# A new order of a unit's work in a cross-attention and feed-forward kernel, with a joint maximum over two banks

## The chip, the cores and the metric

The kernel runs on one core of a Trainium2 chip. The metric is the device time of one launch in microseconds (us), from start to end on that core. Shorter is better. In what follows PE or the tensor engine does matmuls and transposes, ACT is ScalarE, DVE is VectorE, POOL is GpSimd, and SP issues most of the loads and stores.

## What is computed

There are 4 batches of 256 queries (width 128) and 512 context rows (width 96). Each batch goes through layer norm, cross-attention with 16 heads of 64, and a feed-forward layer of which only the first expert counts, since the routing weights are overwritten with one for expert 0.

```python
q, k, v = layernorm(x) @ Wq, ctx @ Wk, ctx @ Wv        # 16 heads of 64
sim = einsum('bhid,bhjd->bhij', q, k) * 64 ** -0.5
attn = softmax(sim, axis=-1)
x = x + einsum('bhij,bhjd->bhid', attn, v) @ Wo + bo
t = layernorm(x)
y = t + relu(t @ w1[0] + b1[0]) @ w2[0] + b2[0]
x = x + layernorm(y) * gamma + beta
```

All inputs and the output are float32.

## The kernel before, in words

The work is cut into 32 units. A unit u is one pair of heads p of one batch b (u = 8 b + p). Its scores are four tiles of 128 queries by 512 keys, numbered 0 to 3: tiles 0 and 1 are the two heads of the first 128 queries, tiles 2 and 3 those of the second. Each tile has a PSUM bank of its own (`score_bank`). For every unit, q and k are projected, and split in a high and a low half (`q_hi`, `q_lo`, `k_hi`, `k_lo`) so that three fast passes give the accuracy of float32. A row maximum goes to DVE (`row_max`), the exponential with its row sum to ACT (`exp_tile`), the reciprocal of the sum to DVE (`row_rden`), the scaling of the tile to POOL (`norm`). The tensor engine then transposes the scaled tiles (`transpose_probs`, half of each into bank `ptr_lo` and half into `ptr_hi`), ACT and DVE copy these two banks out (`keep_transposed`), and the transposed tiles are multiplied with the values (`times_values`).

The units overlap. The loop over u on each engine is written out by hand, and semaphores tie them together; nothing is moved by a scheduler. Slot u of the tensor engine's loop holds the first transposes of u (tiles 0, 1), the scores of u+1, the second transposes of u (tiles 2, 3), a piece of the values of a later batch (`value_piece`), the projection of k for u+2, the product with the values of u-1, and the projection of q for u+2. The other engines' loops treat the tiles of u+1 in slot u. There are eight PSUM banks, all in use: four for scores, two for transposes (k's projection goes into `ptr_hi` behind them), `proj_bank` and `pv_bank`.

In the slots of batches 1 to 3 the previous batch's rest is done between: the output projection of its two tiles in slots p = 1 and 2 (`OUT_SLOTS`), the second layer norm (`norm2`) at the end of slot 3, the hidden layer in 4 and 5 (`HID_SLOTS`), the second layer in 6 (`Y_SLOT`), and the last layer norm on POOL in 7 (`finish_rows`, `store_rows`). In the first slots POOL also splits weights and context (`split`, `split_ctx`) and normalizes the rows of the other batches (`other_rows`). A tail of its own ends the last unit. A plain slot is one with nothing added.

## Time and profile before

| what | before |
|---|---|
| median of three runs | 293.56 us (291.53, 293.56, 293.64) |
| the profiled execution | 291.48 us, its span 289.7 us |
| PE busy | 261.1 us (90%) |
| DVE busy | 207.8 us (72%) |
| ACT busy | 183.5 us (63%) |
| POOL busy | 175.6 us (61%) |
| POOL waited for DVE's reciprocals | 83.2 us in all |
| mean granted clock of TensorE | 0.986 of full |

Busy time counts overlapping records as one stretch, and matmuls are pipelined, so 90% does not say that the tensor engine is the only limit. The chain of waits, followed back from the last instruction, is what ended last at each step. For one unit it is more telling to lay the timelines of the engines side by side, since the same pattern comes again every unit.

### The profile page before, as it was taken

Reading aid. Unit: us, or ns where it says so; the run is one execution under the profiler, and the core shown is the slowest. Engines: PE = TensorE matmul, PEld = TensorE weight load, DVE = VectorE, ACT = ScalarE, POOL = GpSimd, SP = SyncE. Lnnn points to the kernel's source line nnn. Section 1 sums busy time; section 2 is a strip of 40 time slices with the busy share of each in tenths; the row PEclk is TensorE's granted clock in tenths of the full one; section 3 lists DMA queues with packets and bytes.
Section 4 is the critical chain, followed back from the end, with each engine's and each line's share of the span. In section 5 each row is a group of like instructions: output and inputs, shape, how many; then the busy total and the mean of one; then the engine's idle time right before and its main releaser. Section 6 shows DMA issues by size and latency. Waiting matters only on the chain.

```text
span 289.7 us, 6401 instructions
## 1 busy us (share of the span) xinstructions
PE 261.1 (90%) x2472; PEld 184.3 (64%) x2472; DVE 207.8 (72%) x501; ACT 183.5 (63%) x447; POOL 175.6 (61%) x209
## 2 busy tenths in 40 slices
PE   0876989999999997999999998999999999889984
PEld 0655656666666775666766775666766776566763
DVE  2667687887777668777777668777777668777434
ACT  3476666777777556687477567677477567677221
POOL 2469698885555457544595566545495655654742
PEclk9997799999999999999999999999999999999998
DMA  6920000000000000000000000000000000000000
GB/s 188 280 76 2 2 0 2 2 1 2 0 2 0 2 3 1 0 2 2 0 20 0 2 2 1 2 1 2 0 2 18 2 3 1 0 2 3 0 20 18
DMA packets 5582, 4.87 MB, mean 17 GB/s; under 512 B 496, under 2 KB 4592, under 8 KB 5552
## 3 DMA queue, kind: packets, MB, share of 16 engines
q1 hardware_dynamic: 5440, 4.26, 5.5%
q8 instruction: 20, 0.33, 0.5%
q10 hardware_dynamic: 112, 0.20, 0.3%
q14 instruction: 10, 0.08, 0.1%
HBM read 3.93 MB, written 0.52 MB: 15 GB/s over the span
## 4 chain that ended last, share of the span: by engine, by line
PE 67%; ACT 14%; DVE 11%; POOL 4%; DMA 2%; issue 1%; POOLq 0%; DVEq 0%
PE score_bank L654 15%; PE pv_bank L679 11%; ACT probs L360 7%; PE ptr_lo L666 7%; PE proj_bank L615 6%; PE ptr_hi L615 4%; PE pv_bank L685 4%; PE proj_bank L616 3%; PE proj_bank L617 3%; ACT values L356 3%; ACT k_hi L352 3%; DVE negmax L478 3%; PE ptr_hi L617 2%; PE ptr_hi L616 2%; PE pv_bank L700 2%; DVE q_lo L468 2%
## 5 line engine op out<-in xcount | busy, mean ns | idle before, releaser
L230 POOL TENSOR_TENSOR probs<-probs,rden 128x512 f32<-128x512 f32 x128 | 130.4, 1041 | 83.2 <-DVE rden L483 83.2
L360 ACT ACTIVATE probs<-score_bank,negmax 128x512 f32<-128x512 f32 x128 | 87.7, 692 | 37.3 <-DVE negmax L478 36.9
L478 DVE TENSOR_REDUCE negmax<-score_bank 128x1 f32<-128x512 f32 x128 | 84.1, 678 | 7.3 <-PE score_bank L654 7.1
L366 ACT ACTIVATE probsT<-ptr_lo 128x512 f32<-128x512 f32 x63 | 37.4, 593 | 37.6 <-PE ptr_lo L666 37.6
L679 PE MATMUL pv_bank<-probsT,values 128*64 128x256 f32 x496 | 60.4, 385 | 0.0
L487 DVE COPY probsT<-ptr_hi 128x512 f32<-128x512 f32 x63 | 43.1, 683 | 8.5 <-PE ptr_hi L666 8.5
L666 PEld LDWEIGHTS ptr_lo<-ident,probs 64*128 64x128 f32 x504 | 38.8, 141 | 15.6 <-issue 6.1
L679 PEld LDWEIGHTS pv_bank<-probsT,values 128*64 128x64 f32 x496 | 32.9, 136 | 23.6 <-issue 10.0
L666 PE MATMUL ptr_lo<-ident,probs 64*128 64x64 f32 x504 | 43.7, 228 | 4.2 <-ACT values L356 2.1
L666 PE MATMUL ptr_hi<-ident,probs 64*128 64x64 f32 x504 | 43.9, 228 | 0.0
L666 PEld LDWEIGHTS ptr_hi<-ident,probs 64*128 64x128 f32 x504 | 38.7, 141 | 0.4
L483 DVE RECIPROCAL rden<-den 128x1 f32<-128x1 f32 x128 | 20.5, 161 | 24.1 <-ACT probs L360 16.9
L654 PE MATMUL score_bank<-k_hi,q_hi 64*128 64x512 f32 x128 | 28.9, 446 | 8.2 <-DVE q_lo L468 8.2
L360 ACT ACTIVATION_READ_ACCUMULATOR probs<-score_bank,negmax 128x1 f32 x128 | 26.7, 208 | 0.0
L654 PE MATMUL score_bank<-k_hi,q_lo 64*128 64x512 f32 x128 | 25.9, 399 | 0.0
L654 PE MATMUL score_bank<-k_lo,q_hi 64*128 64x512 f32 x128 | 25.8, 397 | 0.0
L459 DVE TENSOR_TENSOR k_lo<-ptr_hi,k_hi 128x512 fp32r<-128x512 f32 x30 | 20.8, 692 | 5.4 <-ACT k_hi L352 3.4
L352 ACT ACTIVATE k_hi<-ptr_hi 128x512 fp32r<-128x512 f32 x30 | 18.0, 599 | 10.0 <-PE ptr_hi L617 10.0
L654 PEld LDWEIGHTS score_bank<-k_hi,q_hi 64*128 64x128 f32 x128 | 12.5, 190 | 11.6 <-DVE q_lo L468 10.2
L203 POOL TENSOR_TENSOR ve<-mv,eps 128x1 f32<-128x1 f32 (+2 forms) x15 | 3.3, 218 | 24.8 <-DVE mv L445 20.0
L356 ACT ACTIVATE values<-proj_bank 128x512 f32<-128x512 f32 x29 | 17.2, 593 | 0.1
L468 DVE SCALAR_TENSOR_TENSOR q_lo<-proj_bank,q_hi 128x256 fp32r<-128x256 f32 x30 | 12.6, 421 | 5.7 <-ACT q_hi L348 5.7
(173 smaller groups left out, 385.5 us busy)
## 6 DMA issues: line engine op xcount, KB each, us to landing
ctx_sb<-in_ctxT SPq DMA_DIRECT2D x1, 576.0 KB, 8.2
wq_sb<-in_Wq SPq DMA_DIRECT2D x2, 256.0 KB, 6.3
wo_sb<-in_Wo SPq DMA_DIRECT2D x1, 512.0 KB, 8.5
w_sb<-in_w SPq DMA_DIRECT2D x2, 256.0 KB, 7.7
wk_sb<-in_Wk SPq DMA_DIRECT2D x2, 192.0 KB, 5.9
wv_sb<-in_Wv SPq DMA_DIRECT2D x2, 192.0 KB, 5.4
x_sb<-in_x SPq DMA_DIRECT2D x1, 384.0 KB, 6.6
out<-out_sb SPq DMA_DIRECT2D x3, 128.0 KB, 1.8
```

What stands on the lines that cost most here:

```text
L230: nc.gpsimd.tensor_tensor(probs[:, u % 2, i, :], probs[:, u % 2, i, :], rden[:, u % 2, i:i + 1].to_broadcast([P, NK]), ALU.mult).then_inc( ...
L352: nc.scalar.activation(k_hi[:, u % 2, :], src[:, :], ACT.Copy).then_inc(k_hi_made, 1)
L356: nc.scalar.activation(values[:, kt, cols(half, HALF)], src[:, :], ACT.Copy).then_inc(v_kept, 1)
L360: nc.scalar.activation(probs[:, u % 2, i, :], score_bank[i][:, :], ACT.Exp, bias=negmax[:, u % 2, i:i + 1], accum_out=den[:, u % 2, i:i + ...
L366: nc.scalar.activation(probsT[:, u % 2, :, :, cols(2 * qt, DH)], src[:, :].rearrange("k (h t q) -> k h t q", h=2, t=KT), ACT.Copy).then_in ...
L459: nc.vector.tensor_tensor(lo, full, hi.bitcast(F32), ALU.subtract).then_inc(s_made, 1)
L478: nc.vector.tensor_reduce(negmax[:, u % 2, i:i + 1], score_bank[i][:, :], AX_X, ALU.max, negate=True).then_inc(maxed, 1)
L487: nc.vector.tensor_copy(probsT[:, u % 2, :, :, cols(2 * qt + 1, DH)], src[:, :].rearrange("k (h t q) -> k h t q", h=2, t=KT)).then_inc(hi_ ...
L615: nc.tensor.matmul(dst, w_hi, m_hi, start=True, stop=False)
L654: ins = nc.tensor.matmul(score_bank[2 * qt + h][:, :], qq[r, s, q], kk[r, s, :], start=(term == 0), stop=(term == 2))
L666: ins = nc.tensor.transpose(dst[:, cols(h * KT + kt, DH)], probs[r, u % 2, 2 * qt + h, cols(kt, P)], ident[r, r])
L679: ins = nc.tensor.matmul(pv_bank[cols(h, DH), 0:NQ], values[:, kt, c:c + DH], probsT[:, u % 2, h, kt, :], start=(kt == 0), stop=(kt == KT ...
```

## The change

The order of the work within a slot is written anew on PE, ACT and DVE, and the banks are dealt out differently.

- On PE, slot u now holds: first transposes of u, scores of u+1, second transposes of u, the product with the values of u-1, the work of the previous batch (into `ptr_hi`), q for u+2 (into `ptr_lo`), k for u+3 (into `proj_bank`), and a piece of values (into `pv_bank`). `k_hi` and `k_lo` have three places instead of two.
- The maxima of tiles 2 and 3 are one DVE instruction over two neighbouring banks (`second_max`), and the reciprocals are taken for two tiles at a time.
- The copy of the attention output (`keep_attn`) moves from DVE to ACT.
- On ACT, the copy of q comes before the exponential of tile 3 instead of behind it, and the copy of k before the exponential of tile 0.
- On DVE, k's low half comes before the reciprocals and the joint maximum. The residual, the finish of y and the x transposes' low half come in the same slot as their matmuls, in front of q's low half. `norm2` moves between the second copy of transposes and k's low half.
- On POOL, the splits and `other_rows` come in later slots. At the start four matmuls on a tile of ones run on PE, whose result is overwritten.

ScalarE's instructions of one plain slot before (`probsT` is the copy of transposes, `probs` an exponential):

```order
L366 ACTIVATE probsT<-ptr_lo 128x8x64
L360 ACTIVATE probs,den<-score_bank,negmax 128x512
L366 ACTIVATE probsT<-ptr_lo 128x8x64
L360 ACTIVATE probs,den<-score_bank,negmax 128x512
L352 ACTIVATE k_hi<-ptr_hi 128x512
L356 ACTIVATE values<-proj_bank 128x512
L360 ACTIVATE probs,den<-score_bank,negmax 128x512 x2
L348 ACTIVATE q_hi<-proj_bank 128x256
```

and those of a plain slot now:

```order
L362 ACTIVATE values<-pv_bank 128x512
L372 ACTIVATE probsT<-ptr_lo 128x8x64
L358 ACTIVATE k_hi<-proj_bank 128x512
L366 ACTIVATE probs,den<-score_banks,negmax 128x512
L372 ACTIVATE probsT<-ptr_lo 128x8x64
L366 ACTIVATE probs,den<-score_banks,negmax 128x512
L378 ACTIVATE attnT<-pv_bank 128x256
L366 ACTIVATE probs,den<-score_banks,negmax 128x512
L354 ACTIVATE q_hi<-ptr_lo 128x256
L366 ACTIVATE probs,den<-score_banks,negmax 128x512
```

The copy of values and of k stand at the front, the copy of the attention output has come in, and q's copy stands between the last two exponentials.

VectorE's instructions of one plain slot before (`negmax` is a maximum, `rden` a reciprocal, `probsT` the copy of transposes):

```order
L487 COPY probsT<-ptr_hi 128x8x64
L478 TENSOR_REDUCE negmax<-score_bank 128x1 x2
L487 COPY probsT<-ptr_hi 128x8x64
L483 RECIPROCAL rden<-den 128x1
L478 TENSOR_REDUCE negmax<-score_bank 128x1
L483 RECIPROCAL rden<-den 128x1
L478 TENSOR_REDUCE negmax<-score_bank 128x1
L459 TENSOR_TENSOR k_lo<-ptr_hi,k_hi 128x512
L483 RECIPROCAL rden<-den 128x1
L493 COPY attnT<-pv_bank 128x256
L483 RECIPROCAL rden<-den 128x1
L468 SCALAR_TENSOR_TENSOR q_lo<-proj_bank,q_hi 128x256
```

and now:

```order
L510 COPY probsT<-ptr_hi 128x8x64
L494 TENSOR_REDUCE negmax<-score_banks 128x1 x2
L510 COPY probsT<-ptr_hi 128x8x64
L475 TENSOR_TENSOR k_lo<-proj_bank,k_hi 128x512
L506 RECIPROCAL rden<-den 128x2
L500 TENSOR_REDUCE negmax<-score_banks 128x2
L484 SCALAR_TENSOR_TENSOR q_lo<-ptr_lo,q_hi 128x256
L506 RECIPROCAL rden<-den 128x2
```

Four reciprocals became two and four maxima three; k's low half went from behind all maxima to before the first reciprocal, and the last reciprocal behind q's low half.

The diff, cut to its core (helpers whose bank alone changes are left out):

```diff
-        score_bank = [bank(f"score_bank{i}") for i in range(4)]
+        score_banks = ctx.enter_context(nc.psum_tensor("score_banks", [P, 4, NK], F32))
+        score_bank = [score_banks[:, i, :] for i in range(4)]
...
-        OUT_SLOTS, HID_SLOTS, Y_SLOT = (1, 2), (4, 5), 6
-        XT_SLOTS = {3: 1, 4: 2}
+        OUT_SLOTS, TT_SLOT, HID_SLOTS, Y_SLOT = (1, 2), 3, (4, 5), 6
+        XT_SLOTS = {4: 1, 5: 2}
 
         def y_bank(fb):
 
-            return proj_bank if fb == LAST - 1 else pv_bank
+            return proj_bank if fb == LAST - 1 else ptr_hi
...
@@ -290,15 +296,18 @@
                     pool.wait_ge(ld_wk[1], 16)
                     split(wk_hi[:, upper], wk_lo[:, upper], wk_sb[:, upper], wk_rest, 0)
                 if u == 1:
+                    pool.wait_ge(ld_wq[1], 16)
+                    split(wq_hi[:, upper], wq_lo[:, upper], wq_sb[:, upper], wq_rest, 0)
+                if u == 2:
                     split_ctx(1)
-                if u == 2:
+                if u == 3:
                     other_rows()
-                if u == 3:
+                if u == 6:
                     split_ctx(2)
-                if u == 4:
+                if u == 7:
+                    x_and_bias()
+                if u == 10:
                     split_ctx(3)
-                if u == 5:
-                    x_and_bias()
                 if fb >= 0 and p == 2:
                     rstd2(fb, 0)
                 if fb >= 0 and p == 3:
@@ -311,9 +320,6 @@
                 if u + 1 < UNITS:
                     norm(u + 1, 0)
                     norm(u + 1, 1)
-                if u == 0:
-                    pool.wait_ge(ld_wq[1], 16)
-                    split(wq_hi[:, upper], wq_lo[:, upper], wq_sb[:, upper], wq_rest, 0)
                 if fb >= 0 and p == 7:
...
+            keep_k_hi(2)
 
             for u in range(UNITS):
                 b, p = divmod(u, PAIRS)
                 fb = b - 1
                 more = u + 1 < UNITS
-
-                if u - 1 in XT_SLOTS:
-                    keep_xT_hi(XT_SLOTS[u - 1])
+                if u > 0 and has_piece(u - 1):
+                    _, half, kt = piece_of(u - 1)
+                    keep_values(pieces_before(u - 1), half, kt)
+                if not more:
+                    keep_attn(u - 1)
                 keep_transposed(u, 0)
-                if fb >= 0 and p - 1 in HID_SLOTS:
-                    keep_hidden(fb, p - 1 - HID_SLOTS[0])
+                if 0 < u and u + 2 < UNITS:
+                    keep_k_hi(u + 2)
                 if more:
                     exp_tile(u + 1, 0)
                 keep_transposed(u, 1, ptr_lo if more else score_bank[2])
                 if more:
                     exp_tile(u + 1, 1)
-                if u + 2 < UNITS:
-                    keep_k_hi(u + 2)
-                if fb >= 0 and p == HID_SLOTS[0]:
+                    if u > 0:
+                        keep_attn(u - 1)
+                    exp_tile(u + 1, 2)
+
+                if u in XT_SLOTS:
+                    keep_xT_hi(XT_SLOTS[u])
+                if fb >= 0 and p == TT_SLOT:
                     keep_tT(fb)
-                if has_piece(u):
-                    _, half, kt = piece_of(u)
-                    keep_values(pieces_before(u), half, kt)
-                if more:
-                    exp_tile(u + 1, 2)
-                    exp_tile(u + 1, 3)
+                if fb >= 0 and p in HID_SLOTS:
+                    keep_hidden(fb, p - HID_SLOTS[0])
                 if u + 2 < UNITS:
                     keep_q_hi(u + 2)
+                if more:
+                    exp_tile(u + 1, 3)
...
+            def second_max(u):
+
+                dve.wait_ge(scored, 4 * u + 4)
+                nc.vector.tensor_reduce(negmax[:, u % 2, 2:4], score_banks[:, 2:4, :], AX_X, ALU.max,
+                                        negate=True).then_inc(maxed, 2)
+
+            def row_rden(u, qt):
+                i = 2 * qt
+                dve.wait_ge(exped, 4 * u + i + 2)
+                nc.vector.reciprocal(rden[:, u % 2, i:i + 2], den[:, u % 2, i:i + 2]).then_inc(rden_made, 2)
...
+            nc.vector.memset(ones[:, :], 1.0).then_inc(ones_made, 1)
...
+            second_max(0)
+            row_rden(0, 0)
+            row_rden(0, 1)
+            keep_k_lo(2)
...
                 keep_transposed(u, 0)
                 if more:
                     row_max(u + 1, 0)
                     row_max(u + 1, 1)
                 keep_transposed(u, 1, ptr_hi if more else score_bank[3])
+                if fb >= 0 and p == TT_SLOT:
+                    norm2(fb, 0)
+                    norm2(fb, 1)
+                if 0 < u and u + 2 < UNITS:
+                    keep_k_lo(u + 2)
                 if more:
                     row_rden(u + 1, 0)
-                    row_max(u + 1, 2)
-                    row_rden(u + 1, 1)
-                    row_max(u + 1, 3)
-                if u + 2 < UNITS:
-                    keep_k_lo(u + 2)
-                if more:
-                    row_rden(u + 1, 2)
-                if u > 0 and more:
-                    keep_attn(u - 1)
-                if more:
-                    row_rden(u + 1, 3)
-                if fb >= 0 and p - 2 == OUT_SLOTS[0]:
-                    norm2(fb, 0)
-                    norm2(fb, 1)
-                if u in (0, 1):
+                    second_max(u + 1)
+
+                if u in XT_SLOTS:
+                    keep_xT_lo(XT_SLOTS[u])
+                if fb >= 0 and p in OUT_SLOTS:
+                    residual(fb, p - OUT_SLOTS[0], ptr_hi)
+                if fb >= 0 and p == Y_SLOT:
+                    finish_y(fb)
+                if u in (1, 2):
                     dve.wait_ge(ld_x1, 16)
-                    stats1(TT + 3 * u, TT + 3 * u + 3)
+                    stats1(TT + 3 * u - 3, TT + 3 * u)
                 if u + 2 < UNITS:
                     keep_q_lo(u + 2)
+                if more:
+                    row_rden(u + 1, 1)
...
+
+            pe.wait_ge(ones_made, 1)
+            for _ in range(4):
+                nc.tensor.matmul(score_bank[3][:, :], ones[:, 0:P], ones[:, :], start=True, stop=True)
...
+            pe.wait_ge(v_kept, 1)
+            project_k(2)
 
             for u in range(UNITS - 1):
...
                 else:
-                    pe.wait_ge(lo_kept, 2 * u)
+
+                    pe.wait_ge(q_lo_made, min(u + 2, UNITS))
+
                     pe.wait_ge(hi_kept, 2 * u)
-                if u > 0:
-
-                    pe.wait_ge(k_lo_made, u + 2)
...
                 transpose_probs(u, 0)
                 scores(u + 1)
                 pe.wait_ge(lo_kept, 2 * u + 1)
                 pe.wait_ge(hi_kept, 2 * u + 1)
                 transpose_probs(u, 1)
-                if has_piece(u):
-                    vb, half, kt = piece_of(u)
-                    if u == 1:
-                        pe.wait_ge(wv_rest, 2)
-                    if half == 0:
-                        pe.wait_ge(ctx_rest, 2 * vb)
-
-                    pe.wait_ge(q_lo_made, u + 2)
-                    value_piece(vb, half, kt)
+                if u > 0:
+
+                    pe.wait_ge(attn_kept, u - 1)
+                    pe.wait_ge(v_kept, pieces_before(u))
+                    times_values(u - 1)
+                pe.wait_ge(hi_kept, 2 * u + 2)
+                if u in XT_SLOTS:
+                    transpose_x(XT_SLOTS[u])
+                if fb >= 0 and p in OUT_SLOTS:
+                    pe.wait_ge(ld_wo, 16)
+                    out_project(fb, p - OUT_SLOTS[0], ptr_hi, range(PAIRS))
+                if fb >= 0 and p == TT_SLOT:
+                    transpose_t(fb, ptr_hi)
+                if fb >= 0 and p in HID_SLOTS:
+                    hidden(fb, p - HID_SLOTS[0])
+                if fb >= 0 and p == Y_SLOT:
+                    second_layer(fb, y_bank(fb))
                 if u + 2 < UNITS:
-                    if u + 2 == 4:
-                        pe.wait_ge(wk_rest, 2)
-                    if u + 2 in (PAIRS, 2 * PAIRS, 3 * PAIRS):
-                        pe.wait_ge(ctx_rest, 2 * ((u + 2) // PAIRS))
-                    pe.wait_ge(hi_kept, 2 * u + 2)
-                    project_k(u + 2, ptr_hi)
-                if fb >= 0 and p == HID_SLOTS[0]:
                     pe.wait_ge(lo_kept, 2 * u + 2)
-                    transpose_t(fb, ptr_lo)
...
                     if u + 2 == 4:
                         pe.wait_ge(wq_rest, 2)
                     if u + 2 == PAIRS:
                         pe.wait_ge(xT_lo_made, 3)
-                    project_q(u + 2)
-                if u > 0:
-                    pe.wait_ge(attn_kept, u)
-                if u in XT_SLOTS:
-                    transpose_x(XT_SLOTS[u])
...
+                    project_q(u + 2, ptr_lo)
+                if u + 3 < UNITS:
+
+                    pe.wait_ge(k_lo_made, u + 3)
+                    if u + 3 == 4:
+                        pe.wait_ge(wk_rest, 2)
+                    if u + 3 in (PAIRS, 2 * PAIRS, 3 * PAIRS):
+                        pe.wait_ge(ctx_rest, 2 * ((u + 3) // PAIRS))
+                    project_k(u + 3)
+                if has_piece(u):
+                    vb, half, kt = piece_of(u)
+                    if u == 0:
+                        pe.wait_ge(wv_rest, 2)
+                        pe.wait_ge(v_kept, 4)
+                    else:
+                        pe.wait_ge(attn_kept, u)
+                    if half == 0:
+                        pe.wait_ge(ctx_rest, 2 * vb)
+                    value_piece(vb, half, kt, pv_bank)
...
+            pe.wait_ge(attn_kept, u - 1)
             times_values(u - 1)
```

## Rows read from the trace of the kernel before

**Rows 1.** Chain of waits, one plain unit: start us, us, engine, what, line.

```profile
86.72 1.34 ACT probs L360 x4
...
88.47 0.43 DVE q_lo L468
```

**Rows 2.** Stretches: bounds, length, busy us of each engine (instructions), clock, DMA.

```profile
12.69:81.64 68.95, 61.94 (x579) 42.73 (x579) 52.53 (x129) 48.54 (x119) 51.60 (x51) 0.95 0.07 17
26.00:32.00 6.00, 5.42 (x43) 4.24 (x41) 3.98 (x14) 2.48 (x6) 4.99 (x6) 0.50 0.01 3
81.64:147.75 66.11, 63.96 (x611) 44.56 (x612) 49.82 (x118) 44.42 (x110) 37.48 (x44) 1.00 0.01 1
213.91:263.39 49.48, 46.96 (x453) 32.95 (x455) 37.02 (x86) 32.31 (x80) 30.18 (x36) 1.00 0.01 4
```

**Rows 3.** Timeline of ScalarE, a plain unit: start us, us, engine, line, operation.

```profile
84.06 0.59 ACT L366 ACTIVATE probsT<-ptr_lo 128x512 f32<-128x512 f32 x1
84.54 0.69 ACT L360 ACTIVATE probs<-score_bank,negmax 128x512 f32<-128x512 f32 x1
...
87.27 0.70 ACT L360 ACTIVATE probs<-score_bank,negmax 128x512 f32<-128x512 f32 x1
...
88.06 0.38 ACT L348 ACTIVATE q_hi<-proj_bank 128x256 fp32r<-128x256 f32 x1
```

**Rows 4.** Timeline of VectorE, the same unit.

```profile
83.89 0.69 DVE L487 COPY probsT<-ptr_hi 128x512 f32<-128x512 f32 x1
84.49 0.15 DVE L483 RECIPROCAL rden<-den 128x1 f32<-128x1 f32 x1
84.56 0.67 DVE L478 TENSOR_REDUCE negmax<-score_bank 128x1 f32<-128x512 f32 x1
...
88.09 0.16 DVE L483 RECIPROCAL rden<-den 128x1 f32<-128x1 f32 x1
```

**Rows 5.** Timeline of GpSimd, the head and the same plain unit.

```profile
17.24 4.04 POOL L230 TENSOR_TENSOR probs<-probs,rden 128x512 f32<-128x512 f32 x4 [6.56 <-DVE rden L483]
...
37.20 0.21 POOL L203 TENSOR_TENSOR ve<-mv,eps 128x6 f32<-128x6 f32 x1
...
41.86 4.04 POOL L230 TENSOR_TENSOR probs<-probs,rden 128x512 f32<-128x512 f32 x4
...
84.73 2.04 POOL L230 TENSOR_TENSOR probs<-probs,rden 128x512 f32<-128x512 f32 x2 [2.34 <-DVE rden L483]
87.66 2.04 POOL L230 TENSOR_TENSOR probs<-probs,rden 128x512 f32<-128x512 f32 x2 [0.89 <-DVE rden L483]
```

**Rows 6.** Timeline of TensorE, the same unit and two with other work.

```profile
83.16 0.21 PE L666 MATMUL ptr_lo<-ident,probs 64*128 64x64 f32 x1
...
85.52 1.95 PE L679 MATMUL pv_bank<-probsT,values 128*64 128x256 f32 x16
87.40 0.38 PE L615 MATMUL proj_bank<-xnT_hi,wq_hi 128*128 128x256 f32 x1
...
90.44 0.21 PE L666 MATMUL ptr_lo<-ident,probs 64*128 64x64 f32 x1
...
104.09 2.05 PE L685 MATMUL pv_bank<-wo_sb,attnT 128*128 128x128 f32 x16
106.07 0.27 PE L666 MATMUL ptr_lo<-ident,probs 64*128 64x64 f32 x1
...
108.06 0.21 PE L666 MATMUL ptr_lo<-ident,probs 64*128 64x64 f32 x1
```

**Rows 7.** Timeline of ScalarE, after the transposes at 106.07.

```profile
106.82 0.60 ACT L366 ACTIVATE probsT<-ptr_lo 128x512 f32<-128x512 f32 x1 [2.29 <-PE ptr_lo L666]
```

**Rows 8.** Timeline of VectorE, scalings of t, beside GpSimd's work and alone.

```profile
113.08 1.61 DVE L455 TENSOR_SCALAR t_sb<-x,mv,rs 128x128 f32<-128x128 f32 x2
...
279.37 0.35 DVE L455 TENSOR_SCALAR t_sb<-x,mv,rs 128x128 f32<-128x128 f32 x1 [0.94 <-POOL rs L205]
```

**Rows 9.** Timeline of ScalarE, hidden layer.

```profile
123.95 0.83 ACT L378 ACTIVATE hid<-pv_bank,b_sb 128x256 f32<-128x256 f32 x2
```

More of the change, by code:

```diff
@@ L76, in xattn_ffn_kernel @@
         ident = sb("ident", [P, P])
+        ones = sb("ones", [P, 512])
         xn = sb("xn", [P, NT, D])
@@ L546, in _ @@
                 more = u + 1 < UNITS
-                if fb >= 0 and p - 1 in OUT_SLOTS:
-                    residual(fb, p - 1 - OUT_SLOTS[0], pv_bank)
-                if u - 1 in XT_SLOTS:
-                    keep_xT_lo(XT_SLOTS[u - 1])
-                if fb >= 0 and p == Y_SLOT + 1:
-                    finish_y(fb)
-                if not more:
-                    keep_attn(u - 1)
                 keep_transposed(u, 0)
@@ L622, in transpose_x @@
                 for t in range(lo, hi):
-                    ins = nc.tensor.transpose(pv_bank[:, cols(t - lo, P)], xn[:, t, :], ident[:, :])
+                    ins = nc.tensor.transpose(xT_bank(g)[:, cols(t - lo, P)], xn[:, t, :], ident[:, :])
                 ins.then_inc(xT_done, 1)
@@ L699, in hidden @@
                 for j in range(2):
-                    ins = nc.tensor.matmul(pv_bank[:, cols(j, NQ)], w1_sb[:, cols(2 * k + j, P)], tT[:, :],
+                    ins = nc.tensor.matmul(ptr_hi[:, cols(j, NQ)], w1_sb[:, cols(2 * k + j, P)], tT[:, :],
                                            start=True, stop=True)
```

94 lines of the change are left out of this document (36 added, 58 removed).

## The prediction, made before the changed kernel ran

> **What bounds the kernel now.** I read the chain of waits first, then the stretches between units, then the timelines of one plain unit engine by engine. A unit is one pair of heads of one batch; there are 32, and the tensor engine runs them in slots: slot u holds transposes of u, scores of u+1, the second transposes of u, and products. In a plain unit the chain runs through ScalarE: the last two exponentials (1.34 us with their sums), the high half of q, then its low half on VectorE (0.43), which the scores wait for [rows 1]. So the scores wait for q, and q's copy on ScalarE stands behind all four exponentials. Eight units of a batch in the steady part take 66.1 us, six more take 49.5, and the first nine 69.0 [rows 2]; the engine's busy share in the eight is 97%, but that counts overlapping ends. A second chain lies close behind: GpSimd scales the third and fourth tile at 87.66 and ends at 89.70 [rows 5]. The second transposes of one plain unit start at 83.16 and of the next, which need this scaling, at 90.44 [rows 6]: a plain unit is 7.3. Today this chain has 0.7 us to spare. The question is what the new order does to it.
>
> **The loop in the new order.** I call the start of the second transposes 0 and follow to the start of the next second transposes. Each hop is a distance between two starts.
> - Transposes to copy out of the bank: 106.07 to 106.82, 0.75 [rows 6, 7].
> - ScalarE: that copy 0.48, then the second exponential, then 0.81 to the reciprocal (87.27 to 88.09, rounded down) [rows 3, 4]: the reciprocal of the first two tiles at 2.04. On VectorE the copy (0.60) and the low half of k, as long, end at 1.95, so ScalarE decides by a hair.
> - Reciprocal to the joint maximum 0.07 [rows 4].
> - The joint maximum is in no row. One maximum of 512 columns is 0.67; a VectorE pass over 256 columns is 0.43 and one over 512 is 0.69 [rows 1, 4], so 512 further columns cost 0.52: 1.2. Bounds: 1.04 (columns alone, 4 x 0.26) and 1.34 (two records). I take 1.2, nearest to how single passes scale, and 0.04 to hand over: third exponential at 3.35.
> - An exponential's record is 0.69 and what follows starts with its end [rows 3]: 0.68, copy of q at 4.03. It has 256 columns and a record of 0.38 against 0.59, whose start-to-start is 0.48: 0.27. Fourth exponential at 4.30.
> - 0.81 to the reciprocal, 5.11; 0.24 to GpSimd (84.49 to 84.73) [rows 4, 5], 5.35; two scalings 2.04 [rows 5], 7.39; hand-over 0.1 (an estimate; those above are 0.04 to 0.06, GpSimd's is slower): **7.5**.
>
> So a plain unit goes from 7.3 to 7.5. The scores wait less: the copy of q is no longer behind the fourth exponential, so the first transposes may start at about 4.9. But the third scaling now starts at 5.35 instead of 4.5 (87.66 less 83.16), since the maximum of the third tile comes only with the fourth, behind one reciprocal, which waits for the second exponential. The wait for q is replaced by a wait for GpSimd. That is the heart of the forecast. The instructions saved on VectorE (32 maxima and 64 reciprocals) are off any other path: that engine is busy only 75% of the eight units.
>
> **Units with other work.** Tensor work of a plain unit: transposes plus scores 1.99 (106.07 to 108.06), products with the values 1.88 (85.52 to 87.40) [rows 6], and by estimate from these shapes transposes 0.55, q 0.45, k and v 0.8 each: 6.5. It fits under 7.5.
> - Output projection (two of eight): values from 0.58 to 2.46, projection 1.98 to 4.44, then q; 0.66 to its copy (87.40 to 88.06), 5.10 [rows 3, 6]. The fourth exponential is queued behind it, 5.37; 6.18, 6.42, 8.46, so 8.6. Tensor work alone: 8.5.
> - Slot 3: two scalings of t now stand between the copy and the low half of k. The pair took 1.61 while GpSimd was scaling, a lone one 0.35 [rows 8]. In the new place GpSimd has nothing to scale until the reciprocal behind them, so I take 0.6 for the pair: reciprocal at 2.55, +0.5; the copy of t on ScalarE +0.27: 8.3. The Trainium skill, "GPSIMD Engine Reference", section 1 Specifications, says that GpSimd shares its SBUF interfaces with VectorE, with contention for two-port modes or two SBUF inputs; by it the price depends on the neighbour, and the trace agrees (0.35 against 0.8 each).
> - Hidden layer (two): the pair of relus, 0.83 as a record and 0.72 start to start, stands between the third exponential and q's copy [rows 9]: 8.2 each.
> - Second layer: like the projection on tensor; the finish of y on VectorE (an estimate 1.3: five short ones) stands before q's low half and the last reciprocal: 8.6.
> - Slot 7: two row passes of GpSimd between the second and third scaling, partly in its idle time: +0.25, 7.75.
> Sum of a batch: 7.5 + 2 x 8.6 + 8.3 + 2 x 8.2 + 8.6 + 7.75 = 65.8 against 66.1: **-0.3 each, -0.6 for two**. The last six units: 7.5 + 17.2 + 8.3 + 16.4 = 49.4 against 49.5: 0.
>
> **The head.** Four matmuls on a constant occupy the tensor engine before the inputs come, so the first projections may run at the higher clock. VectorE's memset lies in its wait for x and costs nothing. First scores are at 12.69 now [rows 2]; bounds 0 and 1.1 gained (all projections ahead halved); I take 0.8, since a copy and a subtraction on each side of the q projection stay: 11.9. The Trainium skill, "TensorE: Matmul & The Clock Gate", Part 1, says that the array runs at half rate until it has been busy for a while; this trace shows the other end of it, a granted clock of 0.50 from 26 to 32 [rows 2] after thin work. Then 8.7 to the second transposes of unit 0, as now (scaling 17.24 + 4.04) [rows 5]; unit 0 about 7.6, 1 and 2 7.5 each. In slot 3 GpSimd makes the other rows: 37.20 to 41.86, 4.66 [rows 5], and four scalings 4.04, with nothing idle between: 8.7. It did this in slot 2 before. Slots 4 and 5 have the x transposes' copies in the loop (0.48 and 0.27, and 0.1 more as slot 3 starts them late): 8.1 and 7.8. Slots 6 and 7: 7.5 each. 11.9 + 8.7 + 62.2 = 82.8 against 83.2 [rows 6]: -0.4. The gain of the head (0.8, and about 1.6 at the slow clock) is eaten by slots 3 to 7.
>
> **The tail.** In slot 30 the finish of y stands before the last reciprocal: +0.4 (bounds 0 and 0.8).
>
> Sum: -0.4 - 0.6 - 0.0 + 0.4 = **-0.6 us**. The profiled execution took 291.48 (span 289.7); of the three runs one agrees with it (291.53) and two stand 2.1 above (median 293.56). The sum says 290.9 at the profile's level and 293.0 at the median's; since I can't tell in which the changed kernel will mostly be, I give 291.8.
>
> **Rivals.**
> - A, forecast: the scaling loop sets the slot, as much as q did. 50%, 289 to 294.
> - B, slower: the joint maximum, or rather its place in the loop, costs more. Everything in its hop is paid in 28 slots: at the upper bound 1.34 it gives +3.6; two more hand-overs of 0.05 give +2.8. It decides from 0.1 us more per slot (+2.9, one per cent). For: the reciprocal and k's low half are within 0.1 of each other, so any slip of either shows. Against: in six slots tensor work is nearly as long and covers it. In the same place, if the two scalings of t keep 1.61, +1.0 three times. 296, 18%.
> - C, faster: the loop is shorter than summed and the tensor engine's 6.5 shows: ten plain units -1.0, four to six hidden-layer ones -0.6, slot 3 -1: -15 in full. Half of it gives 284. For: the engine would then wait for nothing. Against: every hop has a row. 12%.
> - D: the clock falls again near 26 to 32. The slow first units cost about 1.3 us of the head's gain: 292.5 to 294. Idle stretches of 1 to 2 us stay there, though a k and a v projection now fill some. 20%.
> - The change does what it says, judged by the order of instructions; its saving on VectorE is real and simply not on the path.
>
> **From cases to numbers.** One per cent is 2.9 us, about what a measurement here tells from no change. Against the median, faster means below 290.6: C, and nearly half of A (0.12 + 0.22). Slower means above 296.5: half of B, and a few runs of D. The rest is the same. Range: A with D and the bounds of the maximum (-4 to +4), the near half of B and of C: 286.5 to 296.5.
>
> **What would show it.** Right: second transposes wait for GpSimd's scaling in plain units, and no more q_lo wait of the scores; plain unit 7.5; joint maximum 1.2; slot 3's scalings of t 0.35 each; first scores near 11.9; GpSimd's waits for the reciprocal still the largest. Wrong: plain units under 7.2 (C), a joint maximum above 1.3 (B), a granted clock of half in the first units (D).

## The result, and the profile after

The changed kernel takes 296.15 us (median of 13 runs, 294.73 to 299.09), the kernel before 292.08 us in 13 runs beside it. The ratio is 1.0123 with an interval of 1.0082 to 1.0163: slower by a good one per cent. The forecast was 291.8 with no change as the likeliest case, built from a change of -0.6 us. The measured time lies at the very edge of the range that was given (286.5 to 296.5) and at the figure of rival B; what made it, as will be seen, is in the main not what B named. The profiled execution after has a span of 294.4 us against 289.7.

From the page of the profile after: the busy times of the engines, then three groups (operation, output and inputs, count, busy us and mean ns of one, idle time before it and what ended it).

```profile
PE 252.9 (86%) x2480; PEld 182.4 (62%) x2480; DVE 187.2 (64%) x375; ACT 197.4 (67%) x478; POOL 175.5 (60%) x209
...
L236 POOL TENSOR_TENSOR probs<-probs,rden 128x512 f32<-128x512 f32 x128 | 130.5, 1041 | 102.1 <-DVE rden L506 101.8
...
L500 DVE TENSOR_REDUCE negmax<-score_banks 128x2 f32<-128x1024 f32 x32 | 39.1, 1223 | 0.4 <-issue 0.4
...
L506 DVE RECIPROCAL rden<-den 128x2 f32<-128x2 f32 x64 | 10.5, 165 | 13.2 <-ACT probs L366 12.0
```

VectorE is busy 20.6 us less (207.8 before), and ScalarE 13.9 us more (183.5), most of it (12.0) the copy of the attention output that went there. GpSimd's work is the same 175 us, but it now waits 101.8 us for reciprocals instead of 83.2. TensorE is busy 86% of the span. The saving is real, and it buys nothing: every engine but ScalarE has more idle time.

One plain unit after, on ScalarE (start us, us, engine, line, operation):

```profile
79.04 0.60 ACT L372 ACTIVATE probsT<-ptr_lo 128x512 f32<-128x512 f32 x1 [0.40 <-PE ptr_lo L677]
79.53 0.69 ACT L366 ACTIVATE probs<-score_banks,negmax 128x512 f32<-128x512 f32 x1
80.10 0.20 ACT L366 ACTIVATION_READ_ACCUMULATOR probs<-score_banks,negmax 128x1 f32 x1
80.96 0.39 ACT L378 ACTIVATE attnT<-pv_bank 128x256 f32<-128x256 f32 x1 [0.66 <-PE pv_bank L690]
81.77 0.69 ACT L366 ACTIVATE probs<-score_banks,negmax 128x512 f32<-128x512 f32 x1 [0.42 <-DVE negmax L500]
82.36 0.19 ACT L366 ACTIVATION_READ_ACCUMULATOR probs<-score_banks,negmax 128x1 f32 x1
82.44 0.37 ACT L354 ACTIVATE q_hi<-ptr_lo 128x256 fp32r<-128x256 f32 x1
82.71 0.69 ACT L366 ACTIVATE probs<-score_banks,negmax 128x512 f32<-128x512 f32 x1
```

and on VectorE, GpSimd and TensorE, three views of the same stretch:

```profile
79.07 0.69 DVE L510 COPY probsT<-ptr_hi 128x512 f32<-128x512 f32 x1 [0.65 <-PE ptr_hi L677]
79.68 0.68 DVE L475 TENSOR_TENSOR k_lo<-proj_bank,k_hi 128x512 fp32r<-128x512 f32 x1
80.41 0.17 DVE L506 RECIPROCAL rden<-den 128x2 f32<-128x2 f32 x1
80.51 1.23 DVE L500 TENSOR_REDUCE negmax<-score_banks 128x2 f32<-128x1024 f32 x1
82.85 0.43 DVE L484 SCALAR_TENSOR_TENSOR q_lo<-ptr_lo,q_hi 128x256 fp32r<-128x256 f32 x1 [1.12 <-ACT q_hi L354]
83.59 0.17 DVE L506 RECIPROCAL rden<-den 128x2 f32<-128x2 f32 x1 [0.31 <-ACT probs L366]
```

```profile
80.65 2.04 POOL L236 TENSOR_TENSOR probs<-probs,rden 128x512 f32<-128x512 f32 x2
83.83 2.04 POOL L236 TENSOR_TENSOR probs<-probs,rden 128x512 f32<-128x512 f32 x2 [1.14 <-DVE rden L506]
```

```profile
78.32 0.24 PE L677 MATMUL ptr_lo<-ident,probs 64*128 64x64 f32 x1 [0.53 <-POOL probs L236]
...
86.02 0.24 PE L677 MATMUL ptr_lo<-ident,probs 64*128 64x64 f32 x1 [0.53 <-POOL probs L236]
```

Read the loop from the last view: the second transposes start at 78.32 and at 86.02, and both times TensorE waited for GpSimd's scaling. That is the loop of the prediction, 7.70 us long. I call it a step: step u runs from the second transposes of slot u to those of slot u+1. A ledger of the steps (first of each kind, start to start, us), summed up in the last rows:

| step | before | forecast | after |
|---|---|---|---|
| plain | 7.3 | 7.5 | 7.70 |
| p = 1, 2 (output projection) | 8.81 | 8.6 | 8.55 |
| p = 3 (scalings of t) | 8.52 | 8.3 | 8.31 |
| p = 4, 5 (hidden layer) | 8.12, 7.89 | 8.2 | 8.43, 8.43 |
| p = 6 (second layer) | 9.09 | 8.6 | 8.68 |
| p = 7 | 7.56 | 7.75 | 7.85 |
| a batch, steps 8 to 15 | 66.1 | 65.8 | 66.50 |
| steps 24 to 29 | 49.4 | 49.4 | 49.97 |
| first scores | 12.69 | 11.9 | 11.61 |
| second transposes of slot 8 | 83.16 | 82.8 | 86.02 |

Of the 4.7 us between the spans, 2.9 are there at the second transposes of slot 8, two batches add 0.4 and 0.3, the last six steps 0.5, and what follows them 0.6.

The largest single step is the fourth, number 3: 10.15 us, where the forecast had 8.7. GpSimd, then TensorE, then stretches of 2 us (bounds; length, busy us of PE, PEld, DVE, ACT, POOL; granted clock; DMA):

```profile
44.14 0.21 POOL L209 TENSOR_TENSOR ve<-mv,eps 128x6 f32<-128x6 f32 x1
...
48.80 4.03 POOL L236 TENSOR_TENSOR probs<-probs,rden 128x512 f32<-128x512 f32 x4
```

```profile
50.98 0.28 PE L677 MATMUL ptr_lo<-ident,probs 64*128 64x64 f32 x1 [2.13 <-POOL probs L236]
...
51.78 0.82 PE L665 MATMUL score_banks<-k_hi,q_hi 64*128 64x512 f32 x2
...
54.48 0.22 PE L677 MATMUL ptr_lo<-ident,probs 64*128 64x64 f32 x1
```

```profile
48.00:50.00 2.00, 0.85 (x4) 0.38 (x2) 0.59 (x2) 1.98 (x6) 2.00 (x3) 1.00 0.00 0
50.00:52.00 2.00, 1.02 (x18) 1.05 (x20) 0.00 (x0) 0.00 (x0) 2.00 (x3) 0.76 0.00 0
52.00:54.00 2.00, 2.00 (x12) 1.79 (x12) 1.25 (x2) 1.08 (x2) 0.83 (x1) 0.50 0.00 0
```

GpSimd's chain is as forecast: the other rows from 44.14, scalings from 48.80 to 52.83. But TensorE idled 2.13 us before 50.98, and its clock then fell to 0.50, its lower level of 1.2 GHz. The scores take 2.70 us from 51.78 to 54.48, where they take 1.47 at full clock (80.75 to 82.22 in the kernel with single reciprocals below), so the second transposes come 1.65 us after the scaling that they need. Before, the clock was down from 26 to 32 [rows 2]; after, it is 1.00 there. The slow stretch moved, it did not go.

### The profile page after: what moved, and what is told of

The parts are those of the page before. It is cut to its first block and busy times, and to the rows that moved or that the text cites. A ratio compares the mean times of both kernels' runs of the same rounds, so it can differ in the third digit from the quotient of the medians.

```text
span 294.4 us, 6430 instructions
## 1 busy us (share of the span) xinstructions
PE 252.9 (86%) x2480; PEld 182.4 (62%) x2480; DVE 187.2 (64%) x375; ACT 197.4 (67%) x478; POOL 175.5 (60%) x209
## 5 line engine op out<-in xcount | busy, mean ns | idle before, releaser
L236 POOL TENSOR_TENSOR probs<-probs,rden 128x512 f32<-128x512 f32 x128 | 130.5, 1041 | 102.1 <-DVE rden L506 101.8
L366 ACT ACTIVATE probs<-score_banks,negmax 128x512 f32<-128x512 f32 x128 | 88.0, 688 | 31.5 <-DVE negmax L500 15.9
L494 DVE TENSOR_REDUCE negmax<-score_banks 128x1 f32<-128x512 f32 x64 | 41.2, 686 | 1.8 <-PE score_banks L665 1.1
L500 DVE TENSOR_REDUCE negmax<-score_banks 128x2 f32<-128x1024 f32 x32 | 39.1, 1223 | 0.4 <-issue 0.4
L665 PE MATMUL score_banks<-k_hi,q_hi 64*128 64x512 f32 x128 | 28.6, 441 | 0.6 <-DVE q_lo L484 0.6
L665 PE MATMUL score_banks<-k_hi,q_lo 64*128 64x512 f32 x128 | 25.9, 399 | 0.0
L665 PE MATMUL score_banks<-k_lo,q_hi 64*128 64x512 f32 x128 | 25.7, 395 | 0.0
L366 ACT ACTIVATION_READ_ACCUMULATOR probs<-score_banks,negmax 128x1 f32 x128 | 25.6, 200 | 0.0
L475 DVE TENSOR_TENSOR k_lo<-proj_bank,k_hi 128x512 fp32r<-128x512 f32 x31 | 21.2, 682 | 0.8 <-ACT k_hi L358 0.7
L362 ACT ACTIVATE values<-pv_bank 128x512 f32<-128x512 f32 x29 | 17.6, 609 | 2.7 <-PE pv_bank L628 2.7
L358 ACT ACTIVATE k_hi<-proj_bank 128x512 fp32r<-128x512 f32 x31 | 18.4, 593 | 0.0
```

What stands on the lines that cost most here:

```text
L236: nc.gpsimd.tensor_tensor(probs[:, u % 2, i, :], probs[:, u % 2, i, :], rden[:, u % 2, i:i + 1].to_broadcast([P, NK]), ALU.mult).then_inc( ...
L358: nc.scalar.activation(k_hi[:, u % 3, :], src[:, :], ACT.Copy).then_inc(k_hi_made, 1)
L362: nc.scalar.activation(values[:, kt, cols(half, HALF)], src[:, :], ACT.Copy).then_inc(v_kept, 1)
L366: nc.scalar.activation(probs[:, u % 2, i, :], score_bank[i][:, :], ACT.Exp, bias=negmax[:, u % 2, i:i + 1], accum_out=den[:, u % 2, i:i + ...
L475: nc.vector.tensor_tensor(lo, full, hi.bitcast(F32), ALU.subtract).then_inc(s_made, 1)
L494: nc.vector.tensor_reduce(negmax[:, u % 2, i:i + 1], score_bank[i][:, :], AX_X, ALU.max, negate=True).then_inc(maxed, 1)
```

## The experiments

The theory: the step is set by the chain second transposes, second exponential, paired reciprocal, joint maximum, third and fourth exponential, paired reciprocal, two scalings on GpSimd. The joint maximum and the paired reciprocals sit on it, so undoing either must shorten the steps, and a shorter scaling as well. The rivals: ScalarE has become the bound because the attention copy went there, or only the first slots cost. The kernel before was measured again beside each group of experiments (medians 292.08 to 294.10 us), so across groups the ratios compare better than the times.

**Two maxima.** Tiles 2 and 3 get a maximum each again; the same at the start.

```diff
-                    second_max(u + 1)
+                    row_max(u + 1, 2)
+                    row_max(u + 1, 3)
```

> The changed kernel with the joint maximum undone: tiles 2 and 3 get a maximum each, the reciprocals stay in pairs. Theory (the chain second transposes, second exponential, paired reciprocal, joint maximum, third exponential, q copy, fourth exponential, paired reciprocal, two scalings sets the plain slot at 7.70 us): the third exponential starts 0.55 us earlier, after one maximum of 0.68 instead of 1.22; plain slots fall to about 7.15, some 22 of 31 slots gain about 0.5, the whole time falls by about 11 us, to 283 to 286. Rival (ScalarE is the limit since it took over the attention copy; maxima are hidden): no plain slot changes by more than 0.1 and the whole stays at 294 to 297.

Measured: 286.53 us, a little above what was expected, ratio to the kernel before 0.9764 (0.9692 to 0.9837). A plain step is 7.17. VectorE's first reciprocal, then ScalarE's copy of the attention output and third exponential:

```profile
84.48 0.17 DVE L506 RECIPROCAL rden<-den 128x2 f32<-128x2 f32 x1
```

```profile
85.04 0.39 ACT L378 ACTIVATE attnT<-pv_bank 128x256 f32<-128x256 f32 x1 [0.66 <-PE pv_bank L692]
85.32 0.68 ACT L366 ACTIVATE probs<-score_banks,negmax 128x512 f32<-128x512 f32 x1
```

The third exponential starts 0.84 after the first reciprocal instead of 1.36 after it (80.41 to 81.77): 0.52 less, and the step is 0.53 shorter. It now stands right behind the attention copy.

**Single reciprocals**, joint maximum kept. Each reciprocal waits for its own tile; the third stands in front of q's low half.

```diff
-                dve.wait_ge(exped, 4 * u + i + 2)
-                nc.vector.reciprocal(rden[:, u % 2, i:i + 2], den[:, u % 2, i:i + 2]).then_inc(rden_made, 2)
+                dve.wait_ge(exped, 4 * u + i + 1)
+                nc.vector.reciprocal(rden[:, u % 2, i:i + 1], den[:, u % 2, i:i + 1]).then_inc(rden_made, 1)
...
                     row_rden(u + 1, 0)
+                    row_rden(u + 1, 1)
                     second_max(u + 1)
+                    row_rden(u + 1, 2)
...
-                    row_rden(u + 1, 1)
+                    row_rden(u + 1, 3)
```

> The changed kernel with the paired reciprocals undone: one reciprocal per tile, the third right behind the joint maximum, the fourth last; the joint maximum stays. Theory: the third tile's scaling no longer waits for the fourth exponential, so one scaling (1.0 us) instead of two stands behind the last reciprocal; plain slots fall from 7.70 to about 7.0, where q's low half or the scores set them, and the whole falls by about 13 us, to 281 to 285. The hop from an exponential to its reciprocal goes back from 0.88 to 0.82. Rival (ScalarE is the limit): no change of more than 1 us.

Measured: 280.05 us, a little below what was expected, ratio 0.9514 (0.9441 to 0.9586). A plain step is 7.09. The reciprocal of tile 2 comes when its own exponential is done, 0.94 us ahead of the fourth:

```profile
79.47 0.17 DVE L505 RECIPROCAL rden<-den 128x1 f32<-128x1 f32 x1 [0.84 <-ACT probs L366]
...
80.41 0.16 DVE L505 RECIPROCAL rden<-den 128x1 f32<-128x1 f32 x1 [0.24 <-ACT probs L366]
```

Of these 0.94 the step gains 0.61. GpSimd ends at 81.76, but the scores started at 80.75 and hold the second transposes until 82.22.

**Both undone**: the new ring, banks and order, but four maxima and four reciprocals.

```diff
                     row_rden(u + 1, 0)
-                    second_max(u + 1)
+                    row_max(u + 1, 2)
+                    row_rden(u + 1, 1)
+                    row_max(u + 1, 3)
+                    row_rden(u + 1, 2)
...
-                    row_rden(u + 1, 1)
+                    row_rden(u + 1, 3)
```

> Both undone: single maxima and single reciprocals in the order of the kernel before, in the new ring of the slot. Theory: the scaling chain is 1.5 us shorter and no longer sets the slot; plain slots at the tensor engine's own work, 6.5 to 6.8, slots with other work at theirs; whole 276 to 282, faster than the kernel before. Rival: little gain, 292 to 296, as the head (other rows, slow clock) and ScalarE stay as they are.

Measured: 268.12 us, ratio 0.9121 (0.9058 to 0.9183), lower than expected. A plain step is 6.42 us, and TensorE is busy in all of it (stretch of one unit, columns as above):

```profile
69.50:75.92 6.42, 6.42 (x76) 4.64 (x73) 5.27 (x12) 5.54 (x15) 6.38 (x6) 1.00 0.01 4
```

So everything else in the change (the ring, banks, order, the copy on ScalarE, the head) is worth about 26 us against the kernel before beside it (294.10), and the two mergers take all of it back and a little more (28, from 268.12 to 296.15). What the mergers save of VectorE's time is small: it is busy 190.8 us here against 187.2 with them, so 3.6 of the 20.6 us. The run also refutes ScalarE as what holds the step at 7.70, since the attention copy is on it here too.

**Half a scaling.** GpSimd scales 256 of the 512 columns of each tile; the rest of the scaling is left out.

```diff
-                nc.gpsimd.tensor_tensor(probs[:, u % 2, i, :], probs[:, u % 2, i, :],
-                                        rden[:, u % 2, i:i + 1].to_broadcast([P, NK]), ALU.mult).then_inc(normed, 1)
+                nc.gpsimd.tensor_tensor(probs[:, u % 2, i, 0:NK // 2], probs[:, u % 2, i, 0:NK // 2],
+                                        rden[:, u % 2, i:i + 1].to_broadcast([P, NK // 2]), ALU.mult).then_inc(normed, 1)
```

> The changed kernel, but GpSimd scales only the first 256 of the 512 columns of each tile (the other half of the probabilities stays unscaled), so each scaling takes about half of 1.02 us. Theory: the scalings are on the chain that sets the slot; the two behind the last reciprocal give back 1.0 us, plain slots fall from 7.70 to about 7.0, whole 280 to 285. Rival (ScalarE or the joint maximum's length alone, with GpSimd's scaling hidden): under 1 us in all.

Measured: 279.66 us, ratio 0.953 (0.9467 to 0.9592). Two scalings take 1.19 us instead of 2.04, yet the plain step falls by 0.52 only, to 7.18 (7.0 was expected). GpSimd, then TensorE:

```profile
85.72 1.19 POOL L236 TENSOR_TENSOR probs<-probs,rden 128x256 f32<-128x256 f32 x2 [2.00 <-DVE rden L506]
```

```profile
85.73 0.48 PE L665 MATMUL score_banks<-k_hi,q_hi 64*128 64x512 f32 x2
```

The scaling ends at 86.91, and the scores, which start at 85.73, hold the second transposes until 87.22. So GpSimd was on the chain, and a second chain through q's copy, the first transposes and the scores, with the joint maximum in it too, lies about half a microsecond behind.

**The joint maximum first.** It stays one instruction, but stands right behind the copy of the transposes.

```diff
-                if 0 < u and u + 2 < UNITS:
-                    keep_k_lo(u + 2)
                 if more:
-                    row_rden(u + 1, 0)
                     second_max(u + 1)
+                    row_rden(u + 1, 0)
+                if 0 < u and u + 2 < UNITS:
+                    keep_k_lo(u + 2)
```

> The changed kernel with the joint maximum kept, but put right behind VectorE's copy of the transposes, ahead of the paired reciprocal and of the low half of k. Theory (its place behind the reciprocal, which waits for the second exponential, is what costs): the joint maximum starts 1.35 us after the second transposes instead of 2.19, the third exponential then stands right behind the copy of the attention output, at 2.92 instead of 3.45, and a plain slot falls from 7.70 to 7.17 us; in all about what two single maxima gave, 286 to 288 us. Rival (the size of the joint maximum costs, 1.22 us before anything can use it): the third exponential moves by the 0.1 us of the reciprocal alone, 294 to 296 us.

Measured: 286.4 us, ratio 0.9737 (0.9646 to 0.9828), plain step 7.17, as the theory had it. VectorE, then ScalarE:

```profile
73.75 1.22 DVE L500 TENSOR_REDUCE negmax<-score_banks 128x2 f32<-128x1024 f32 x1
74.88 0.15 DVE L506 RECIPROCAL rden<-den 128x2 f32<-128x2 f32 x1
```

```profile
75.03 0.38 ACT L378 ACTIVATE attnT<-pv_bank 128x256 f32<-128x256 f32 x1 [0.66 <-PE pv_bank L690]
75.31 0.68 ACT L366 ACTIVATE probs<-score_banks,negmax 128x512 f32<-128x512 f32 x1
```

The third exponential stands right behind the attention copy, and the maximum no longer decides: at this place its 1.22 us are hidden. Place and length cost together, since at the old place two shorter maxima gained the same 0.53. Either cure ends at the attention copy, which the change moved to ScalarE; with the reciprocals in pairs it is the next thing on the chain. The new place has a price too: step p = 7 takes 8.24 instead of 7.85.

**Two reciprocals behind the one wait.**

```diff
-                nc.vector.reciprocal(rden[:, u % 2, i:i + 2], den[:, u % 2, i:i + 2]).then_inc(rden_made, 2)
+                nc.vector.reciprocal(rden[:, u % 2, i:i + 1], den[:, u % 2, i:i + 1]).then_inc(rden_made, 1)
+                nc.vector.reciprocal(rden[:, u % 2, i + 1:i + 2], den[:, u % 2, i + 1:i + 2]).then_inc(rden_made, 1)
```

> The changed kernel with each reciprocal of two columns issued as two of one column, back to back behind the same wait (for the second exponential of the pair). The distance from the start of the exponential to the start of the reciprocal is 0.88 us in the changed kernel and 0.81 with single reciprocals that wait for one tile each; the prediction had taken 0.81. Theory (it is the two-column instruction that starts later): the distance goes back to 0.81 at both places of the loop, a plain slot falls from 7.70 to 7.56 us, and the kernel gains 0.14 us in some twenty slots, 3 us: 293 us. Rival (the distance comes from the place of the instruction in VectorE's queue): plain slots stay at 7.70, 296.1 us.

Measured: 293.34 us, ratio 1.0007 (0.9963 to 1.0051), plain step 7.58. ScalarE's fourth exponential and the reciprocal behind it:

```profile
81.00 0.69 ACT L366 ACTIVATE probs<-score_banks,negmax 128x512 f32<-128x512 f32 x1
```

```profile
81.81 0.17 DVE L506 RECIPROCAL rden<-den 128x1 f32<-128x1 f32 x1 [0.24 <-ACT probs L366]
```

0.81 again, against 0.88 (82.71 to 83.59) with the two-column instruction, and 0.81 at the first reciprocal as well (77.87 to 78.68). The step fell by 0.12, close to twice 0.07, and the time is the 293 us that was expected.

**No constant matmuls** in the changed kernel:

```diff
-            pe.wait_ge(ones_made, 1)
-            for _ in range(4):
-                nc.tensor.matmul(score_bank[3][:, :], ones[:, 0:P], ones[:, :], start=True, stop=True)
```

> The changed kernel without the four matmuls on the tile of ones at the start. Theory (their work puts TensorE's clock up earlier, so that the first scores come at 11.6 us instead of 12.7): the first scores at 12.3 to 12.7 us, and the end 0.7 to 1.1 us later, 296.8 to 297.5 us against 296.15. Rival (the earlier scores come from the new order of the start, the matmuls do nothing): first scores at 11.6 as now, 296.1 us.

Measured: 298.81 us, above what was expected, ratio 1.0173 (1.0091 to 1.0256). First scores at 12.45 instead of 11.61, and the second transposes of slot 8 at 86.83 instead of 86.02. The direction is the theory's, but this does not show it: the intervals of the two kernels overlap, 0.8 us of the 1.5 between the two spans is another thing, a fall of the clock at 267 us (below), and the start scatters between executions by as much. The kernel with all single, which has the constant matmuls, has its first scores at 12.45 too:

```profile
12.45 0.50 PE L668 MATMUL score_banks<-k_hi,q_hi 64*128 64x512 f32 x2 [0.58 <-DVE q_lo L484]
```

Over the ten profiled executions with constant matmuls the first scores come at 11.14 to 12.45, and 3.70 to 4.58 us after the first k projection starts; over the two without, at 12.45 and 12.69, and 4.89 and 5.11 after it. So the matmuls shorten this stretch by 0.3 to 1.4 us, and how much of the 0.84 is theirs stays open.

**Constant matmuls in the kernel before**, nothing else:

```diff
+            nc.vector.memset(ones[:, :], 1.0).then_inc(ones_made, 1)
...
+            pe.wait_ge(ones_made, 1)
+            for _ in range(4):
+                nc.tensor.matmul(score_bank[3][:, :], ones[:, 0:P], ones[:, :], start=True, stop=True)
```

> The kernel before with the four matmuls on a tile of ones at the start, nothing else. Theory: first scores at 11.6 to 11.9 us instead of 12.7, and the end 0.6 to 1.0 us earlier, 291.0 to 291.5 us against 292.1. Rival (no effect, the new order of the start brought it): 292.1 us.

Measured: 291.87 us, ratio 0.9953 (0.991 to 0.9995), so just clear of no change against the kernel before beside it (293.14). First scores at 11.57 in the profiled execution, as expected, but its span is only 0.4 us shorter. Two stretches show where the rest went:

```profile
16.00:18.00 2.00, 0.17 (x1) 0.00 (x0) 0.44 (x4) 2.00 (x6) 1.87 (x2) 1.00 0.72 201
18.00:20.00 2.00, 1.69 (x20) 1.68 (x22) 0.55 (x1) 0.82 (x2) 2.00 (x3) 0.59 0.01 2
```

TensorE has done its first projections earlier and then idles longer for GpSimd's first scaling; the clock falls at 18 us, and the scores of unit 1 take 2.69 us (19.12 to 21.81). The second transposes of unit 0, at 21.81, are then later than before (21.43).

**GpSimd's first slots dealt out.** The variance part of the other rows goes to slot 2, `split_ctx(1)` to slot 4, VectorE's statistics to slots 0 and 1.

```diff
                 if u == 2:
-                    split_ctx(1)
+                    other_rstd()
                 if u == 3:
                     other_rows()
+                if u == 4:
+                    split_ctx(1)
...
-                if u in (1, 2):
+                if u in (0, 1):
...
-                    stats1(TT + 3 * u - 3, TT + 3 * u)
+                    stats1(TT + 3 * u, TT + 3 * u + 3)
```

> The changed kernel with GpSimd's work in the first slots dealt out: other_rows loses its variance part to slot 2 and keeps centring and scaling in slot 3, split_ctx(1) goes from slot 2 to slot 4, and VectorE's statistics come a slot earlier. Theory (the slots 3 and 4, 8.1 and 10.15 us long, are held up by GpSimd behind other_rows, and TensorE's clock halves in the idle time at 50 to 54 us): the length from the second transposes of u=3 to those of u=4 falls from 10.15 to about 8.2, no granted clock of 0.50 is left there, other slots gain up to 0.7 because of the 0.6 us of the third maxima that are no longer late, so 1.5 to 2.5 us in all: 293.6 to 294.7 us. Rival (the work of the first slots is limited by its sum, 25 us of GpSimd over six slots, wherever it stands): 295.5 to 296.5 us.

Measured: 294.17 us, ratio 1.0041 (0.9999 to 1.0083), in the theory's range. Step 3 is 7.70 instead of 10.15, step 2 7.70 instead of 8.13, step 1 8.07 instead of 7.70, and the granted clock is 1.00 from 48 to 52:

```profile
50.00:52.00 2.00, 1.52 (x24) 1.07 (x22) 1.65 (x3) 1.50 (x4) 1.96 (x3) 1.00 0.04 8
```

The eight steps behind unit 0 take 63.10 us instead of 65.57. Another 0.5 of the 3.0 us between the two spans is there at the first scores already (11.14). The steps from slot 8 on are as they were, 7.70 for a plain one, so the first slots are not all of the cost.

**Both**: all single, and GpSimd dealt out.

> The changed kernel with single maxima and single reciprocals (268.12 us in its own run) and GpSimd's first slots dealt out as in the kernel with the rows spread. Theory (the stall behind other_rows is there for itself): 0.5 to 2.5 us off, 265.6 to 267.6 us. Rival (with single operations the slots have slack for it): 268.1 us.

Measured: 265.24 us, ratio 0.9042 (0.8994 to 0.9091), 28 us under the kernel before beside it (293.14) and the lowest of all, though the interval overlaps that of all single (0.9058 to 0.9183). The step of slot 3 is 6.99 instead of 8.93. TensorE is busy 93% of its span:

```profile
PE 244.0 (93%) x2480; PEld 182.1 (69%) x2480; DVE 190.4 (72%) x471; ACT 192.0 (73%) x478; POOL 173.7 (66%) x209
```

## Why the prediction was wrong, step by step

- *The scaling loop takes over from q's copy*: right. Second transposes wait for GpSimd, and undoing either merger or halving the scaling shortens the step. The wait for q's low half did not go, as the prediction had said of the scores; it moved to the first transposes ahead of them. Two of the waits after (us in total, times, longest):

```profile
PE ptr_lo L677 <- DVE q_lo L484: 14.9, 21, 1.7
PE ptr_lo L677 <- POOL probs L236: 14.9, 25, 2.1
```

- *The length of the loop, 7.5*: this term failed; it is 7.70. From the views above, from start to start, measured against forecast: transposes to the second exponential 1.21 (1.23), to the reciprocal **0.88 (0.81)**, to the joint maximum 0.10 (0.07), to the third exponential 1.26 (1.24), to q's copy 0.67, to the fourth 0.27, to the reciprocal **0.88 (0.81)**, to GpSimd 0.24, to the next second transposes **2.19 (2.14)**. I had read 0.81 from a reciprocal of one column and used it for one of two. The kernel with two single reciprocals behind the wait gets 0.81 back. The rest is mostly the last hop, where TensorE starts 0.15 after GpSimd's record ends and 0.1 was estimated. Rival B had named such a slip, at 0.10 to 0.13 a step, but looked for it at the joint maximum; it was 0.2 and came from the hops on either side. That the time is B's 296 is in part luck.
- *The joint maximum 1.2*: right, 1.223 in the mean. By the Trainium skill, "Vector Engine (DVE) Microarchitecture Reference", section 5.2 Measured stream behaviour on trn2, a pass costs about 1.04 ns a column and 75 ns on top, so 1.14 for the joint one by estimate. The trace agrees: 1.13 from start to start (73.75 to 74.88, joint maximum first).
- *Output slots 8.6, slot 3 8.3, second layer 8.6*: 8.55, 8.31, 8.68. The two scalings of t took 0.59 together with GpSimd idle, 0.6 forecast, where they took 1.61 beside its scalings [rows 8].
- *Hidden layer 8.2 each, slot 7 7.75*: 8.43 and 7.85. The relus cost 0.73 over a plain step as forecast; the miss is the loop's. So a batch is 66.50, not 65.8: +0.4 and +0.3 instead of -0.6 for two, and the last six steps +0.5 instead of 0.
- *The head, -0.4*: failed, +2.9. First scores came at 11.61 (11.9 forecast). The eight steps behind unit 0 are 65.57 us, not 62.2. Step 3 has 1.45 of this (10.15 for 8.7), and 1.2 of that is the scores at the lower clock: the sum let GpSimd's 8.7 us fill the step and had no slow matmuls behind it. The rest is the loop, 0.2 each time, and steps 0 (8.05 for 7.6) and 2 (8.13 for 7.5). Step 2 is 7.70 where `split_ctx(1)` is elsewhere; what makes step 0 longer was not separated. In all, the forecast missed by 5.3 us (+4.7 in the spans for -0.6): by an estimate from the ledger some 3.3 are the loop's 0.2 a step, 1.2 the slow scores of slot 3, and 0.7 what steps 0 and 2 have beyond that.
- *Rival D* (the clock falls again in the head, near 26 to 32) happened at 50 to 54 instead, in slot 3, where the prediction had priced GpSimd's full load and nothing else.
- *Rival C* (TensorE's own 6.5 shows) did not come in this kernel. With single operations it does, at 6.42.
- *Tail +0.4*: +0.6.
- *The saving on VectorE is off the path*: half the truth. The instructions saved were off it; the waiting that merging brings is on it, and the prediction never priced the ring without it. It took the new chain for a part of the new order. The order alone allows 6.42, which is TensorE's own work (6.5 in the prediction's estimate); the mergers add 1.28.

The Trainium skill, "VectorE: DVE Perf Modes", section Rules for kernel authors, says of chained VectorE operations "Minimize op *count*, not sems". For VectorE's own time the runs agree: with 96 operations fewer it is busy 187.2 us instead of 190.8. For the kernel the measurement decides otherwise: 28 us more (268.12 against 296.15), because the first tile's result waits for the second's input.

## What to carry to other kernels

Merging two operations into one makes the first result wait for the second input. Where the first result is on the chain between engines, price that as "how much later does the next engine start". For the reciprocals it was 0.94 us, the distance between two exponentials, against 0.08 us of VectorE's time for one reciprocal more (81.81 to 81.89 with two behind the one wait). Where a joint operation is wanted, put it at the point where its own input is ready, not behind something that waits. And where a stretch leaves TensorE idle for long, price the matmuls behind it at both clocks: here 2.13 us of idling were followed by the lower clock, at a cost of 1.2 us, and 1.74 us late in the same execution were not.

## What the runs showed of the hardware

- A reciprocal of two columns started 0.88 us after the start of the exponential it waited for, one of one column 0.81, though the records of the reciprocals themselves differ by 0.01 (0.17 and 0.16). Why is open.
- The granted clock in the stretches reads 1.00 at 8 to 10 us whether constant matmuls ran or not. The records tell otherwise. With them the second pass of the first k projection takes 0.40 us, without them 0.63; it is 0.39 or 0.40 in all ten profiled executions with them, and 0.63 in both without. The first row is of the changed kernel, the second of the one without constant matmuls:

```profile
7.81 0.40 PE L627 MATMUL proj_bank<-ctx_lo,wk_hi 96*128 96x512 f32 x1
```

```profile
8.12 0.63 PE L627 MATMUL proj_bank<-ctx_lo,wk_hi 96*128 96x512 f32 x1
```

- The fall of the clock late in the kernel came in some profiled executions and not in others of nearly the same program. Without constant matmuls, whose slots from 8 on are otherwise the same to 0.02 us, slot 30 had it:

```profile
266.00:268.00 2.00, 0.93 (x18) 0.93 (x20) 0.59 (x2) 1.23 (x4) 0.42 (x1) 0.82 0.00 0
268.00:270.00 2.00, 2.00 (x12) 1.63 (x12) 1.20 (x2) 0.60 (x1) 1.62 (x2) 0.50 0.00 0
```

  TensorE had idled 1.74 us for q's low half before it, up to 267.07. The changed kernel idled the same 1.74 us, up to 266.29, and kept 1.00. That fall cost 0.78 us in one step (9.21 against 8.43). With half a scaling the idle time was 1.97 us, the granted clock 0.50 from 250 to 252, and the step 9.41 against 7.90. What decides between the two is open.
